# The node update of a graph network: normalization moved from ScalarE and GpSimd to VectorE, a copy moved to ScalarE, one lag fewer

**Profile.** How to read it: one execution, slowest core, us unless ns; L and a number is a source line. 1 busy time by engine, 2 the same in 40 slices (tenths; PEclk the granted TensorE clock), 3 DMA queues, 4 the chain that set the end, 5 groups by cost and what they waited for, 6 DMA issues and landing times. The chain is left out here.

```text
span 2244.2 us, 55506 instructions
## 1 busy us (share of the span) xinstructions
PE 1650.3 (74%) x9003; PEld 1223.4 (55%) x9003; DVE 1627.5 (73%) x7012; ACT 571.2 (25%) x1705; POOL 1601.7 (71%) x1726
## 2 busy tenths in 40 slices
PE   6788777777777787777876776667666776666676
PEld 5455455544545554554546666556665666656652
DVE  6567666666766666666757888777887878878777
ACT  5222222222222222222642222222222222222213
POOL 4777777777777777775657777777777777777732
PEclk9999999999999999999878889998999989999987
DMA  6333333333333333332134444444444444444431
GB/s 212 97 98 98 97 97 97 93 101 98 93 97 98 97 97 97 97 97 76 43 90 119 125 127 122 129 122 127 126 122 126 121 128 125 123 126 126 125 87 63
DMA packets 157805, 243.50 MB, mean 109 GB/s; under 512 B 55407, under 2 KB 102793, under 8 KB 157449
## 3 DMA queue, kind: packets, MB, share of 16 engines
q0 software_dynamic: 77280, 158.78, 26.4%
q1 hardware_dynamic: 72532, 78.25, 11.4%
q10 hardware_dynamic: 7637, 2.94, 0.6%
HBM read 226.50 MB, written 13.26 MB: 107 GB/s over the span
## 5 line engine op out<-in xcount | busy, mean ns | idle before, releaser
L677 POOL DMA_INDIRECT rows<-table,indices x805 | 761.1, 946 | 259.5 <-issue 246.0
L628 POOL DMA_INDIRECT rows<-table,indices x805 | 761.3, 946 | 255.3 <-issue 255.0
L809 ACT ACTIVATE ends<-ps,is_end 128x96 f32<-128x96 f32 x832 | 215.6, 342 | 789.8 <-PE ps L1027 600.0
L1297 DVE TENSOR_TENSOR_SCAN scanned<-stream,ps 96x512 f32<-96x512 f32 x208 | 252.4, 1213 | 161.5 <-PE ps L1019 156.3
L1191 DVE TENSOR_SCALAR onehot<-ps,dst_rel,gate 128x128 f32<-128x128 f32 x832 | 338.0, 407 | 43.2 <-DVE gate L1181 36.8
L1007 PE MATMUL ps<-onehot,ends 128*96 128x128 f32 x1664 | 255.7, 302 | 112.5 <-ACT ends L809 100.3
L1276 DVE TENSOR_SCALAR onehot<-ps,dst_rel 128x128 f32<-128x128 f32 x832 | 283.4, 341 | 53.5 <-PE ps L1035 48.1
L897 PE MATMUL ps<-w_edge,stream 128*128 128x384 f32 x832 | 308.0, 493 | 2.4 <-ACT edge_work L751 2.4
L915 PE MATMUL ps<-rows,ident 128*128 128x384 f32 x416 | 188.1, 534 | 159.0 <-DMA rows<-table,indices 158.6
L1007 PEld LDWEIGHTS ps<-onehot,ends 128*96 128x96 f32 x1664 | 216.6, 182 | 145.7 <-ACT ends L809 132.1
L1019 PE MATMUL ps<-ident,rows 128*96 128x128 f32 x806 | 147.9, 312 | 183.6 <-DMA rows<-table,indices 181.9
(11 more groups left out here) (125 smaller groups left out, 1538.7 us busy)
## 6 DMA issues: line engine op xcount, KB each, us to landing
stream<-same_dst SPq DMA_DIRECT2D x208, 192.0 KB
direct_rows<-table ACTq DMA_DIRECT2D x1800, 0.8 KB
direct_rows<-table ACTq DMA_DIRECT2D x1800, 0.8 KB
rows<-table,indices POOLq DMA_INDIRECT x1610
direct_rows<-table SPq DMA_DIRECT2D x1410, 0.8 KB
direct_rows<-table SPq DMA_DIRECT2D x1410, 0.8 KB
stream<-in_edge_attr_t SPq DMA_DIRECT2D x52, 256.0 KB
table<-rows SPq DMA_DIRECT2D x13, 386.0 KB, 3.2
```

What stands on the lines that cost most here:

```text
L628: nc.gpsimd.indirect_dma_start(rows[:, slot, j * ROW0:(j + 1) * ROW0], None, table0[:, :], bass.IndirectOffsetOnAxis(ap=indices[:, at % (4 ...
L677: nc.gpsimd.indirect_dma_start(rows[:, slot, j * ROW1:(j + 1) * ROW1], None, table1[:, :], bass.IndirectOffsetOnAxis(ap=indices[:, at % (4 ...
L1297: nc.vector.tensor_tensor_scan(scanned[:, slot % 2, :], stream[0:D, slot, :], ps[0:D, slot % 2, :], 0.0, ALU.mult, ALU.max).then_inc(scan_ ...
```

**Starting point.**

- median of 3 runs: 2245.09 us (2243.76 to 2249.26)
- the profiled execution's own time, span: 2246.22 us, 2244.2 us
- busy: PE, VectorE, ScalarE, GpSimd: 1650.3, 1627.5, 571.2, 1601.7 us
- node update, first Gelu to last copy out of PSUM: 1064.8 to 1149.0 us
- busy in 1064.8 to 1149.0: PE, VectorE, ScalarE, GpSimd: 67.3, 55.3, 50.5, 47.7 us
- first and last gather of the second edge pass: 1152.9, 2159.8 us

**Reference program.**

```python
h = jnp.maximum(_layernorm(x, axis=-1), 0.0)
# layer 0
aggregated = jax.ops.segment_sum(messages * gates, dst, num_segments=x.shape[0])
combined = jnp.concatenate([h, aggregated], axis=-1)
update = _gelu(combined @ uW1 + ub1) @ uW2 + ub2
r = h + update
mu = jnp.mean(r, axis=-1, keepdims=True)
var = jnp.mean(jnp.square(r - mu), axis=-1, keepdims=True)
x = x + (r - mu) * jax.lax.rsqrt(var + 1e-05) * ln_g + ln_b
# layer 1
h = jnp.maximum(_layernorm(x, axis=-1), 0.0)
hp = jax.nn.relu(h @ W_pool + b_pool)   # h and hp are gathered per edge
```

**Modification.** VectorE now does the normalization of layer 0 in two rounds of four passes: right behind the moments it takes (r - mean) * ln_g, while GpSimd takes the power of the variance, and one step later it multiplies by that power and adds x. The four activations of ScalarE and the multiplication of GpSimd that did this, and VectorE's small product of mean and power, are gone. The copy of the turned tile from PSUM to SBUF goes from VectorE to ScalarE. The lags behind it become one smaller, and the walk has four lags instead of five.

```diff
--- before.py
+++ after.py
@@ -303,14 +303,12 @@
         update_stats = sem("update_stats")
         update_eps = sem("update_eps")
         update_rstd = sem("update_rstd")
-        update_scaled = sem("update_scaled")
+        update_centered = sem("update_centered")
         update_x_added = sem("update_x_added")
         update_bn_stats2 = sem("update_bn_stats2")
         update_stats2 = sem("update_stats2")
         update_eps2 = sem("update_eps2")
         update_rstd2 = sem("update_rstd2")
-        update_nmr = sem("update_nmr")
-        update_normalized = sem("update_normalized")
         update_nmr2 = sem("update_nmr2")
         update_h_rows = sem("update_h_rows")
         update_turned = sem("update_turned")
@@ -532,13 +530,13 @@
             sp.wait_ge(ones_made, GROUP)
 
             def store1(step):
-                if (c := step.item(5)):
+                if (c := step.item(4)):
                     at, slot, turn = c
                     wait(sp, update_evac, at + 1)
                     sp.dma_start(tile_rows(table1)[:, bass.ds(at * 4, 4), :],
                                  out_rows[:, slot, :].rearrange("p (t f) -> p t f", f=ROW1))\
                       .then_inc(update_stored[slot], 16)
-            walk(sp, NCH, 5, RING, 2 * RING, store1)
+            walk(sp, NCH, 4, RING, 2 * RING, store1)
 
 
             for slot in range(RING):
@@ -633,7 +631,7 @@
 
 
             def update(step):
-                if (c := step.item(3)):
+                if (c := step.item(2)):
                     at, slot, turn = c
                     wait(pool, update_stats2, at + 1)
                     wait(pool, update_rstd2, at)
@@ -644,13 +642,6 @@
                     wait(pool, update_h_rows, at - 1)
                     nc.gpsimd.tensor_tensor(rstd2[:, slot % 2, :], var_eps2[:, :], power[:, :], ALU.pow)\
                       .then_inc(update_rstd2, 1)
-                if (c := step.item(2)):
-                    at, slot, turn = c
-                    wait(pool, update_normalized, at + 1)
-                    hold(pool, pool_passed)
-                    y = y_tile[:, slot % 2, :, :]
-                    nc.gpsimd.tensor_tensor(y, y, scale_ln[:, :].unsqueeze(1).to_broadcast([P, 4, D]), ALU.mult)\
-                      .then_inc(update_scaled, 1)
                 if (c := step.item(1)):
                     at, slot, turn = c
                     wait(pool, update_stats, at + 1)
@@ -659,10 +650,10 @@
                     nc.gpsimd.tensor_scalar(var_eps[:, :], mv[:, slot % 2, :, 1], LN_EPS, None, ALU.add)\
                       .then_inc(update_eps, 1)
                     wait(pool, update_eps, at + 1)
-                    wait(pool, update_normalized, at - 1)
+                    wait(pool, update_x_added, at - 1)
                     nc.gpsimd.tensor_tensor(rstd[:, slot % 2, :], var_eps[:, :], power[:, :], ALU.pow)\
                       .then_inc(update_rstd, 1)
-            walk(pool, NCH, 5, RING, 2 * RING, update)
+            walk(pool, NCH, 4, RING, 2 * RING, update)
 
 
             for slot in range(RING):
@@ -755,20 +746,17 @@
 
 
             def update(step):
-                if (c := step.item(2)):
-                    at, slot, turn = c
-                    wait(act, update_nmr, at + 1)
-                    wait(act, update_x_added, at - 1)
-                    for j in range(4):
-                        last = nc.scalar.activation(y_tile[:, slot % 2, j, :], h_tile[:, slot % 2, j, :], ACT.Identity,
-                                                    bias=nmr[:, slot % 2, j:j + 1], scale=rstd[:, slot % 2, j:j + 1])
-                    last.then_inc(update_normalized, 1)
                 if (c := step.item(0)):
                     at, slot, turn = c
                     wait(act, update_hidden, at + 1)
                     wait(act, update_product, at - 1)
                     nc.scalar.activation(u_chunk[0:D, slot % 2, :], ps[0:D, slot % 2, :], ACT.Gelu).then_inc(update_gelu, 1)
                 if (c := step.item(4)):
+                    at, slot, turn = c
+                    wait(act, update_turned, at + 1)
+                    nc.scalar.activation(h_feat[0:D, bass.ds(at * CHUNK, CHUNK)], ps[0:D, 4 + slot % 2, :], ACT.Copy)\
+                      .then_inc(update_copied, 1)
+                if (c := step.item(3)):
                     at, slot, turn = c
                     wait(act, update_nmr2, at + 1)
                     wait(act, update_stored[slot], turn * 16)
@@ -778,13 +766,13 @@
                                                     .rearrange("p a f -> p (a f)"), ACT.Relu,
                                                     bias=nmr2[:, slot % 2, j:j + 1], scale=rstd2[:, slot % 2, j:j + 1])
                     last.then_inc(update_h_rows, 1)
-                if (c := step.item(5)):
+                if (c := step.item(4)):
                     at, slot, turn = c
                     wait(act, update_pooled, at + 1)
                     nc.scalar.activation(out_rows[:, slot, :].rearrange("p (t f) -> p t f", f=ROW1)[:, :, D + 1:ROW1],
                                          ps[:, 6 + slot % 2, 0:4 * D].rearrange("p (t f) -> p t f", f=D), ACT.Relu)\
                       .then_inc(update_evac, 1)
-            walk(act, NCH, 5, RING, 2 * RING, update)
+            walk(act, NCH, 4, RING, 2 * RING, update)
 
 
             def self_part(step):
@@ -975,7 +963,7 @@
                                                 h_feat[:, bass.ds(at * CHUNK + j * P, P)],
                                                 w_pool[:, :], start=True, stop=True)
                     last.then_inc(update_pooled, 1)
-            walk(pe, NCH, 5, RING, 2 * RING, update)
+            walk(pe, NCH, 4, RING, 2 * RING, update)
 
 
             pe.wait_ge(update_evac, NCH)
@@ -1206,43 +1194,42 @@
 
 
             def update(step):
-                if (c := step.item(4)):
+                if (c := step.item(3)):
                     at, slot, turn = c
                     wait(dve, update_rstd2, at + 1)
                     wait(dve, update_h_rows, at - 1)
                     minus_mean_rstd(mv2, rstd2, nmr2, slot % 2, update_nmr2)
-                if (c := step.item(3)):
-                    at, slot, turn = c
-                    chunk = x_nodes[:, bass.ds(at * 4, 4), :]
-                    wait(dve, update_scaled, at + 1)
-                    nc.vector.tensor_tensor(chunk, chunk, y_tile[:, slot % 2, :, :], ALU.add)\
-                      .then_inc(update_x_added, 1)
+                if (c := step.item(2)):
+                    at, slot, turn = c
+                    wait(dve, update_rstd, at + 1)
+                    wait(dve, update_centered, at + 1)
+                    for j in range(4):
+                        last = nc.vector.scalar_tensor_tensor(
+                            out=node_tile(x_nodes, at, j), in0=y_tile[:, slot % 2, j, :],
+                            scalar=rstd[:, slot % 2, j:j + 1], in1=node_tile(x_nodes, at, j), op0=ALU.mult, op1=ALU.add)
+                    last.then_inc(update_x_added, 1)
                     wait(dve, update_x_added, at + 1)
                     moments(lambda j: node_tile(x_nodes, at, j), mv2, slot % 2, (update_bn_stats2, 4 * at + 4), update_stats2)
-                if (c := step.item(2)):
-                    at, slot, turn = c
-                    wait(dve, update_rstd, at + 1)
-                    wait(dve, update_normalized, at - 1)
-                    minus_mean_rstd(mv, rstd, nmr, slot % 2, update_nmr)
-                if (c := step.item(5)):
-                    at, slot, turn = c
-                    wait(dve, update_turned, at + 1)
-                    nc.vector.tensor_copy(h_feat[0:D, bass.ds(at * CHUNK, CHUNK)], ps[0:D, 4 + slot % 2, :])\
-                      .then_inc(update_copied, 1)
                 if (c := step.item(1)):
                     at, slot, turn = c
                     wait(dve, update_product, at + 1)
-                    wait(dve, update_normalized, at - 1)
+                    wait(dve, update_centered, at - 1)
                     nc.vector.tensor_tensor(h_tile[:, slot % 2, :, :], ps[:, 2 + slot % 2, 0:4 * D]
                                             .rearrange("p (t f) -> p t f", f=D),
                                             h_nodes[:, bass.ds(at * 4, 4), :], ALU.add).then_inc(update_residual, 1)
                     wait(dve, update_residual, at + 1)
                     moments(lambda j: h_tile[:, slot % 2, j, :], mv, slot % 2, (update_bn_stats, 4 * at + 4), update_stats)
+                    wait(dve, update_stats, at + 1)
+                    for j in range(4):
+                        last = nc.vector.scalar_tensor_tensor(
+                            out=y_tile[:, slot % 2, j, :], in0=h_tile[:, slot % 2, j, :],
+                            scalar=mv[:, slot % 2, j, 0:1], in1=scale_ln[:, :], op0=ALU.subtract, op1=ALU.mult)
+                    last.then_inc(update_centered, 1)
             for j in range(GROUP):
```

(21 more changed lines are left out.)

**Predicted.** The prediction took the update between the edge passes, stepped by in-order VectorE, to be on the path: +21 us in twelve steps, -5 in the drain, net +16 tempered to +15, giving 2260 us, range 2248 to 2268.

**After the run.** The kernel needs nearly the same time, 0.31% more.

The kernel after takes 2252.19 us (median of 8 runs, 2248.19 to 2252.87) against 2244.43 us (median of 8 runs, 2241.30 to 2249.26) of the kernel before: a ratio of 1.0031, 95% interval 1.0020 to 1.0042. It is slower, by 7.8 us in the medians, about half of what was forecast. The profiled execution took 2252.65 us with a span of 2250.7 us, 6.5 us longer than before.

What follows compares the result with a forecast made beforehand.

Steps and rivals of the forecast that it cites:

- The update lies on the path: Update of 13 chunks between the edge passes: GpSimd waits for its last table store, so a later store moves the end one to one.
- Four passes over 128x96: VectorE in the update: four such passes estimated at 1.0 us; with copy, x addition and small product removed, 0.6 us more per step.
- The x addition has to wait for the power of the same chunk: VectorE in the update: x addition needs GpSimd's power of the same chunk (1.04 us), with only the centring to hide it.
- Centring and power can't overlap: VectorE and GpSimd in the update: serialized, a step takes about 6.8 us and twelve steps 81.6 us, +21 us.
- the forecast's step: One update step, serialized: moments 1.18, centring 1.15, epsilon and power 1.35, product 0.25, x addition 1.15, moments 1.18, residual 0.7.
- The drain gets 5 us shorter, by one lag: From last residual to first gather of the second edge pass: one lag less, 23.5 us becomes about 18.5, -5 us.
- The sum: Whole kernel: +21 us in the steps and -5 in the drain, net +16, tempered to +15 for a partly shared port.
- The other way that was named: Update: power and centring overlap, step 5.9 us, +10 and -5, 2250 us, no real change; outcome "same" had chance 0.29.

**Why the prediction was right in direction and twice too large.**

The main cause of the measured outcome: only the centring and a small product now stand on VectorE between the moments of a chunk and its x addition, which needs the power that GpSimd makes from these moments, and VectorE idles for it 0.71 us in the first chunk and 0.63 us in each of the other 12, 8.3 us in all. With the power of the chunk before in its place, so that nothing waits and the values of x differ, the kernel took 2244.7 us, ratio 1.0002 (0.9992 to 1.0011) to the kernel before; with the x addition one lag later and the arithmetic kept, 2243.72 us, ratio 0.9997 (0.9987 to 1.0006). The kernel after took 2252.19 us. In the traces the loss has three terms: the 12 steps between first and last residual grew by 5.4 us without the wait and by another 6.5 us with it, and the drain behind them shrank by 5.7 us.

- *The update lies on the path and its end moves the whole end.* Right. GpSimd's first gather of the second edge pass came 6.2 us later and the span grew by 6.5 us.
- *Four passes over 128x96 take about 1.0 us, and VectorE gains 0.6 us of work per step.* Right: both rounds took 1.01 us, and without the wait a step in the middle took 5.42 us instead of 4.80. The 12 steps grew by only 5.4 us, since VectorE idled more in the first steps of the kernel before.
- *The x addition has to wait for the power of the same chunk.* Right, and the main cause; its size hangs on the next step.
- *Centring and power can't overlap, since both inputs of the centring are in SBUF; a step takes 6.8 us and 12 steps cost 21 us more.* Wrong, and this is the step that failed. The centring took 1.01 us with the power running beside it, the power 1.18 us instead of 1.04, and a step 6.04 us: 12 steps cost 11.95 us more (72.52 against 60.57). The terms of the forecast's step add up to 6.96 us (it gives 6.9). In them centring, epsilon, power and small product follow one another, 2.75 us from the start of the centring to that of the x addition; measured are 1.71 us (1107.29 to 1109.00), 1.04 us less, as much as the power takes in the kernel before. The forecast took the power's 1.04 us as time in which GpSimd keeps VectorE out. It was read from a 128x384 multiplication of GpSimd, behind which a small product of VectorE took 0.39 us instead of 0.13. That reading holds for such a multiplication: with one put beside the x addition, VectorE's four passes took 1.74 us instead of 1.01 and the kernel 2260.03 us. It does not carry over to a power of 4 elements per partition, and the trace of the kernel before had a row that spoke against it: there the x addition over 128x384, with both inputs in SBUF, started 0.25 us ahead of another such power of 1.21 us and kept its 0.56 us beside it. Whether the number of elements or the operation makes the difference was not separated; the power was not run on a wide tile.
- *The drain gets 5 us shorter, by one lag.* The size is right, 5.7 us measured (from the last residual to the first gather 17.76 us instead of 23.45), in part by luck: with the lag put back the drain took 21.2 us, so the lag is 3.4 us of it, and 2.3 us were in no term of the forecast. Two parts can be read from the traces. From the last residual to the end of the moments of x it is 6.1 us (1141.38 to 1147.47) instead of 9.0 (1129.48 to 1138.52); the activations of ScalarE and the multiplication of GpSimd are no longer between the two moments. From there to the last copy out of PSUM it is 7.7 us (to 1155.18) instead of 10.5 (to 1149.00): in the kernel before, TensorE turned the last chunk behind the pooled product of the chunk before (1142.80 to 1144.82), and in the kernel after that product (1147.83 to 1149.85) was over before the last chunk's rows were there (1150.86). What in the change brings this second part was not tested.
- *The sum.* Forecast +21 and -5, tempered to +15; measured +11.95 and -5.69, together +6.3. The other way that was named, power and centring overlapping with a step of 5.9 us and 2250 us in all, is what happened, with a step of 6.04 us and 2252.19 us. Called no real change in the forecast, it is a loss of 0.31% (0.20 to 0.42).

The Trainium skill, "SBUF — State Buffer", section "Who interferes with whom", says that a VectorE instruction with two inputs in SBUF contends with a GpSimd instruction that reads SBUF; by its section "SBUF: two separate sides" the one that starts first gets the shared pair of ports for its whole instruction while the other blocks fully. The multiplication beside the x addition agrees: the pass that it stood beside took 1.05 us instead of 0.31 and ended 0.11 us after it. The power does not agree with the whole instruction, if that is taken as the time that the profile reports: the centring began and ended at full pace beside it, and so did the x addition where the power had started 0.62 us ahead of it. The power's own time grew by 0.14 us, less than one centring pass lasts.

The same skill, "Perfetto Trace Analysis", section "GPSIMD Engine Instruction", advises to treat the span of a GpSimd instruction in a profile as unreliable and to time it by spacing. This case shows a related trap: the power's span (1.18 us, to 1108.97) was right as a latency, since VectorE's x addition started 0.03 us after its end, and wrong as the time in which VectorE is kept out.

**What to carry to other kernels.**

A lag taken from a software pipeline is paid for in every step if it puts a slow little operation of another engine between two parts of the busiest engine: here some 0.63 us in each of 13 chunks. What it gives back is less than the shorter drain shows, since the first steps get fuller: of the two kernels in which nothing waits, the one with five lags took 83.73 us from the first residual to the first gather, the one with four 83.18. Before pricing contention between two engines, look for a row in which just these two instructions run beside each other; the length of a bar does not tell. A power over 4 elements per partition with a bar of 1.18 us cost VectorE's passes nothing, a multiplication over 384 elements with one of 0.99 us cost them 0.73 us. Idle time on the busiest engine is no free room for work that waits for a third engine: with a copy of 0.68 us moved into the 0.63 us gap, the kernel took 2258.37 us in the median of four runs, and its profiled execution had 5.3 us of new waits within the 12 steps, all of them where TensorE was busy throughout and its tile came late.

**What the runs showed of the hardware that was not expected.**

GpSimd's power over 128x4 elements takes 1.04 us, as long as its multiplication over 128x384 (0.99 to 1.05 us), and beside VectorE's passes with two SBUF inputs it takes 1.17 to 1.20 us; the passes themselves lose nothing, even where the power started first. The same passes lose 0.73 us beside the multiplication, all of it in the one pass that stands beside it (1.05 us instead of 0.31). In one and the same stage the granted TensorE clock was 1.00 in one stretch of 20 us of the kernel before (1105 to 1125 us) and 0.75, a mean of the two levels of 1.2 and 2.4 GHz, in the same stretch of the kernel after, with TensorE busy 17.6 and 20.0 us of the 20. VectorE's chain hid that in the kernel after, whose steps there took 6.00 to 6.02 us at a clock of 0.50 and of 1.00, and did not once VectorE itself waited for TensorE's tile.
